# Experts' first layer 12 blocks ahead of the second, one root for two layer norms, and a new order of the work before the experts

## The diff under test

The lead LAG goes from 9 to 12 blocks, and with it the ring of gelu results (RING = LAG + 2). In the experts, `shares_turned` moves from block 4 to block 8, `shares(0)` from 6 to 10, and the turn of the residual from block 4 to block 11. ScalarE's `shares_out` moves from block 3 to block 8.

The norm of the block's input (L4) and the first norm inside it (L5) follow each other on the same rows. Before, L5 took its own statistics from the normalised rows `x1`. Now its root is worked out from the variance of L4: with v' = v / (v + e), v' + e = (v (1 + e) + e*e) / (v + e), so the product of both roots is (v (1 + e) + e*e) ** -0.5; the rows are taken from `h`. VectorE makes one small operation (`vare5`) in place of two on the statistics, and GpSimd one power in place of an addition and a power.

All four lists have a new order; the diff shows TensorE's and ScalarE's from the second layer on, VectorE's and GpSimd's likewise.

```diff
-LAG = 9
+LAG = 12
...
 ORDER = {
     "tensor": """
...
-        scores1.0 scores1.1 turn3.2 turn3.3 weight1.0 proj1.1 oturn1.0 weight1.1 oproj1.0 scores1.2 oturn1.1 scores1.3
-        oproj1.1 weight1.2 keep_scores1_3.1 weight1.3 oturn1.2 keep_oturn1_1.1 oproj1.2 keep_oproj1_0.1 oturn1.3
-        keep_weight1_3.1 turn5.0 turn5.1 oproj1.3 proj2.0 keep_oproj1_3.1 turn5.2 scores2.0 turn5.3 scores2.1 proj2.1
-        turn2.0 turn2.1 scores2.2 weight2.0 scores2.3 turn2.2 oturn2.0 weight2.1 weight2.2 oturn2.1 oproj2.0 turn2.3
-        oproj2.1 oturn2.2 weight2.3 oproj2.2 turn6.0 oturn2.3 keep_oproj2_2.1 oproj2.3 keep_oproj2_3.1 keep_oturn2_1.1
-        keep_oproj2_2.1 keep_oturn2_2.1 turn6.1 keep_oturn2_1.1 turn6.2 keep_oturn2_3.2 turn6.3 logits.0 logits.1
-        logits.2 logits.3 keep_turn6_2.1 keep_logits_1.1
...
+        scores1.1 turn3.2 turn3.3 keep_scores1_0.1 proj1.1 weight1.0 scores1.2 oturn1.0 weight1.1 oproj1.0 scores1.3
+        oturn1.1 weight1.2 oproj1.1 weight1.3 oturn1.2 turn5.0 oproj1.2 turn5.1 oturn1.3 proj2.0 oproj1.3 scores2.0
+        turn5.2 turn5.3 scores2.1 proj2.1 turn2.0 scores2.2 scores2.3 turn2.1 weight2.0 weight2.1 oturn2.0 turn2.2
+        oproj2.0 oturn2.1 turn2.3 oproj2.1 weight2.2 weight2.3 oturn2.2 keep_weight2_2.1 keep_oturn2_1.1 oturn2.3
+        oproj2.2 oproj2.3 keep_oturn2_2.1 keep_oturn2_1.1 keep_oproj2_3.2 keep_oproj2_1.1 turn6.0 turn6.1
+        keep_oproj2_2.1 turn6.2 keep_oturn2_0.1 keep_oturn2_3.1 keep_oturn2_2.1 turn6.3 logits.0 logits.1 logits.2
+        logits.3
     """,
     "vector": """
...
-        weigh1.2 res1.1 weigh1.3 y5.0 norm1.2 x1.1 norm1.3 y5.1 res1.2 x1.2 res1.3 y5.2 x1.3 y5.3 softmax2.0
-        softmax2.1 softmax2.2 norm2.0 softmax2.3 norm2.1 norm2.2 res2.0 res2.1 y6.0 norm2.3 rparts.0 res2.2 y6.1
-        res2.3 y6.2 y6.3 low6.0 low6.1 low6.2 low6.3
...
+        weigh1.3 norm1.2 res1.1 y5.1 norm1.3 res1.2 y5.2 res1.3 y5.3 x1.0 x1.1 x1.2 softmax2.0 softmax2.1 rparts.0
+        softmax2.2 x1.3 softmax2.3 norm2.0 norm2.1 res2.0 res2.1 y6.0 norm2.2 norm2.3 y6.1 res2.2 res2.3 y6.2 y6.3
+        low6.0 low6.1 low6.2 low6.3
     """,
     "scalar": """
...
-        turn3_out.3 high1.0 proj1_out.1 oturn1_out.0 oturn1_out.1 erf1.2 erf1.3 high1.1 high1.2 high1.3 high2.0
-        high2.1 high2.2 oturn1_out.2 oturn1_out.3 turn5_out.0 turn5_out.1 proj2_out.0 turn5_out.2 high2.3 turn5_out.3
-        exp2.0 exp2.1 proj2_out.1 turn2_out.0 exp2.2 turn2_out.1 turn2_out.2 rready.0 oturn2_out.0 exp2.3 oturn2_out.1
-        turn2_out.3 oturn2_out.2 oturn2_out.3 high6.0 high6.1 high6.2 high6.3 logits_out.0 logits_out.1 logits_out.2
-        logits_out.3 gelu_set.0
...
+        high1.0 erf1.1 proj1_out.1 erf1.2 oturn1_out.0 gelu_set.0 erf1.3 oturn1_out.1 oturn1_out.2 turn5_out.0
+        turn5_out.1 high1.1 oturn1_out.3 rready.0 high1.2 proj2_out.0 turn5_out.2 turn5_out.3 exp2.0 proj2_out.1
+        turn2_out.0 exp2.1 high1.3 turn2_out.1 high2.0 high2.1 exp2.2 oturn2_out.0 exp2.3 high2.2 oturn2_out.1
+        turn2_out.2 turn2_out.3 oturn2_out.2 oturn2_out.3 high6.0 high6.1 high6.2 high2.3 high6.3 logits_out.0
+        logits_out.1 logits_out.2 logits_out.3
     """,
     "gpsimd": """
...
-        rstd5.3 clear.0 low1.1 low1.2 low1.3 low2.0 low2.1 low2.2 low2.3 hx.0 rstd6.0 rstd6.1 hx.1 hx.2 rstd6.2 hx.3
-        rstd6.3 second.0
...
+        low1.0 low1.1 low1.2 low1.3 low2.0 low2.1 rstd6.0 low2.2 rstd6.1 hx.0 rstd6.2 rstd6.3 low2.3 hx.1 hx.2
+        second.0 hx.3 clear.0
     """,
 }
...
-        SCALED = (L1, L3, L4, L5, L6)
+        SCALED = (L1, L3, L5, L4, L6)
...
+            def root_again(i):
+                pool.wait_ge(*after(L5, "mv", i))
+                nc.gpsimd.tensor_tensor(rstd5[:, i:i + 1], vare5[:, i:i + 1], halfneg[:, :], ALU.pow
+                                        ).then_inc(LN[i]["rstd"], 1)
...
-                if j == 4:
+                if j == 8:
                     shares_turned()
+                if j == 10:
+                    shares(0)
+                if j == LAG - 1:
                     for i in range(T):
                         residual_turned(i)
-                if j == 6:
-                    shares(0)
...
-                if j == 3:
+                if j == 8:
                     shares_out()
...
-                g, b = (0, 1) if L == L5 else (2, 3)
-                nc.vector.scalar_tensor_tensor(y[:, i, 0:D], x1[:, i, :], mv[:, i, 0:1], gains[:, g, :],
+                src, root, g, b = (h, rstd5, 0, 1) if L == L5 else (x1, rstd, 2, 3)
+                nc.vector.scalar_tensor_tensor(y[:, i, 0:D], src[:, i, :], mv[:, i, 0:1], gains[:, g, :],
                                                ALU.subtract, ALU.mult).then_inc(vector_own, own_v.one())
...
-                nc.vector.scalar_tensor_tensor(y[:, i, 0:D], y[:, i, 0:D], rstd[:, i:i + 1], gains[:, b, :],
+                nc.vector.scalar_tensor_tensor(y[:, i, 0:D], y[:, i, 0:D], root[:, i:i + 1], gains[:, b, :],
                                                ALU.mult, ALU.add).then_inc(LN[i]["y"], 1)
...
                 ln_stats(L, i, stream)
+                if L == L4:
+                    variance_again(i)
+
+            def variance_again(i):
...
+                dve.wait_ge(*after(L4, "mv", i))
+                nc.vector.tensor_scalar(vare5[:, i:i + 1], mv[:, i, 1:2], 1.0 + EPS_LN, EPS_LN * EPS_LN, ALU.mult, ALU.add
+                                        ).then_inc(LN[i]["mv"], 1)
 
             def second_stream(i):
-
                 ln_apply(L4, h, x1, i)
-                dve.wait_ge(*after(L4, "y", i))
-                ln_stats(L5, i, x1)
```

More of the change, by code:

```diff
@@ L58 @@
     "tensor": """
[L59 to L63, removed]
@@ L69 @@
-        keep_oproj2_2.1 keep_oturn2_2.1 turn6.1 keep_oturn2_1.1 turn6.2 keep_oturn2_3.2 turn6.3 logits.0 logits.1
-        logits.2 logits.3 keep_turn6_2.1 keep_logits_1.1
+        qk0.0 turn1.2 turn1.3 scores0.0 val0.0 val0.1 turn0.0 scores0.1 quant.0 qk0.1 weight0.0 val0.2 val0.3 turn0.1
+        oturn0.0 scores0.2 scores0.3 weight0.1 turn0.2 oproj0.0 oturn0.1 weight0.2 oproj0.1 oturn0.2 turn0.3 oproj0.2
+        rturn.0 rturn.1 weight0.3 up.0 up.1 keep_up_0.1 oturn0.3 oproj0.3 keep_oturn0_2.1 rturn.2 up.2 keep_up_2.1
@@ new lines @@
+        keep_oturn0_3.1 keep_up_0.1 keep_up_1.2 hturn.0 hturn.1 rturn.3 down.0 down.1 up.3 keep_hturn_0.1
+        keep_down_0.1 turn3.0 keep_up_3.2 keep_hturn_1.1 turn3.1 proj1.0 hturn.2 hturn.3 down.2 down.3 scores1.0
+        scores1.1 turn3.2 turn3.3 keep_scores1_0.1 proj1.1 weight1.0 scores1.2 oturn1.0 weight1.1 oproj1.0 scores1.3
+        oturn1.1 weight1.2 oproj1.1 weight1.3 oturn1.2 turn5.0 oproj1.2 turn5.1 oturn1.3 proj2.0 oproj1.3 scores2.0
+        turn5.2 turn5.3 scores2.1 proj2.1 turn2.0 scores2.2 scores2.3 turn2.1 weight2.0 weight2.1 oturn2.0 turn2.2
@@ L71 @@
+        oproj2.0 oturn2.1 turn2.3 oproj2.1 weight2.2 weight2.3 oturn2.2 keep_weight2_2.1 keep_oturn2_1.1 oturn2.3
+        oproj2.2 oproj2.3 keep_oturn2_2.1 keep_oturn2_1.1 keep_oproj2_3.2 keep_oproj2_1.1 turn6.0 turn6.1
+        keep_oproj2_2.1 turn6.2 keep_oturn2_0.1 keep_oturn2_3.1 keep_oturn2_2.1 turn6.3 logits.0 logits.1 logits.2
+        logits.3
     """,
     "vector": """
-        masks.0 qk0_out.0 softmax0.0 val0_out.0 val0_out.1 softmax0.1 qk0_out.1 mean.0 val0_out.2 ternary.0 norm0.0
@@ L79 @@
-        softmax2.1 softmax2.2 norm2.0 softmax2.3 norm2.1 norm2.2 res2.0 res2.1 y6.0 norm2.3 rparts.0 res2.2 y6.1
-        res2.3 y6.2 y6.3 low6.0 low6.1 low6.2 low6.3
+        masks.0 qk0_out.0 softmax0.0 val0_out.0 val0_out.1 mean.0 softmax0.1 qk0_out.1 ternary.0 norm0.0 val0_out.2
+        val0_out.3 softmax0.2 softmax0.3 norm0.1 res0.0 rows.0 norm0.2 scale1.0 res0.1 rows.1 int1.0 scale1.1 int1.1
+        res0.2 rows.2 norm0.3 scale1.2 gated.0 gated.1 root2.0 int1.2 root2.1 res0.3 rows.3 scale2.0 scale2.1 scale1.3
@@ new lines @@
+        int2.0 int2.1 int1.3 gated.2 res_f.0 res_f.1 y3.0 gated.3 y3.1 root2.2 root2.3 scale2.2 scale2.3 int2.2 int2.3
+        proj1_out.0 res_f.2 res_f.3 y3.2 y3.3 weigh1.0 weigh1.1 proj1_out.1 norm1.0 weigh1.2 norm1.1 res1.0 y5.0
+        weigh1.3 norm1.2 res1.1 y5.1 norm1.3 res1.2 y5.2 res1.3 y5.3 x1.0 x1.1 x1.2 softmax2.0 softmax2.1 rparts.0
+        softmax2.2 x1.3 softmax2.3 norm2.0 norm2.1 res2.0 res2.1 y6.0 norm2.2 norm2.3 y6.1 res2.2 res2.3 y6.2 y6.3
+        low6.0 low6.1 low6.2 low6.3
@@ L81 @@
     """,
     "scalar": """
[L83 to L87, removed]
@@ L88 @@
-        turn3_out.3 high1.0 proj1_out.1 oturn1_out.0 oturn1_out.1 erf1.2 erf1.3 high1.1 high1.2 high1.3 high2.0
-        high2.1 high2.2 oturn1_out.2 oturn1_out.3 turn5_out.0 turn5_out.1 proj2_out.0 turn5_out.2 high2.3 turn5_out.3
-        exp2.0 exp2.1 proj2_out.1 turn2_out.0 exp2.2 turn2_out.1 turn2_out.2 rready.0 oturn2_out.0 exp2.3 oturn2_out.1
-        turn2_out.3 oturn2_out.2 oturn2_out.3 high6.0 high6.1 high6.2 high6.3 logits_out.0 logits_out.1 logits_out.2
-        logits_out.3 gelu_set.0
```

(21 more changed lines are left out.)

## The computation

```python
h = tokens(x)                                   # patches @ W + positions
h = h + L0_attn(layernorm(h))                   # causal softmax attention, 12 heads of 64
h = h + L0_ffn(layernorm(h))                    # ternary weights, rows rounded to 8 bits
h = h + L1_attn(layernorm(h))                   # erf attention with rotary positions, 12 heads of 16
h = h + L1_ffn(layernorm(h))                    # the block below

# L1_ffn, x = layernorm(h) as it comes in
def _layernorm(x, g, b):
    m = jnp.mean(x, axis=-1, keepdims=True)
    v = jnp.var(x, axis=-1, keepdims=True)
    return (x - m) * jax.lax.rsqrt(v + LN_EPS) * g + b
x = x + _attention(_layernorm(x, ln1_g, ln1_b), Wqkv, Wproj)
x = x + _moe(_layernorm(x, ln2_g, ln2_b), Wrouter, W1, W2)
# _moe: best 2 of 8 experts by x @ Wrouter, softmax over the two, and for every expert
#   h = gelu(x @ W1e); acc = acc + we_e * (h @ W2e)      W1e 192x768, W2e 768x192
```

## Baseline

| | |
|---|---|
| time, median of 3 | 232.53 us (232.24 to 233.66) |
| profiled execution, time | 231.74 us |
| its span, slowest core (core 1) | 229.9 us, granted clock 0.978 |
| its span, fastest core (core 6) | 225.0 us, granted clock 1.000 |
| PE busy | 213.8 us, 93% |
| DVE / ACT / POOL busy | 158.3 / 122.2 / 102.3 us |
| chain that ended last | PE 73%, DVE 11%, issue 6%, ACT 4%, POOL 3%, DMA 3% |

### Profiler output for the unedited kernel

How to read it: one execution, slowest core, us unless ns; L and a number is a source line. 1 busy time by engine, 2 the same in 40 slices (tenths; PEclk the granted TensorE clock), 3 DMA queues, 4 the chain that set the end, 5 groups by cost and what they waited for, 6 DMA issues and landing times.

```text
span 229.9 us, 4682 instructions; the slowest of 8 cores (225.0 to 229.9 us)
## 1 busy us (share of the span) xinstructions
PE 213.8 (93%) x1770; PEld 193.2 (84%) x1770; DVE 158.3 (69%) x371; ACT 122.2 (53%) x267; POOL 102.3 (45%) x135
## 2 busy tenths in 40 slices
PE   8989899999974888899999999989999999999993
PEld 8869479679953676698898999879999999999993
DVE  0065462599899798636976546875499997996782
ACT  2001428616572556501946848325589788886562
POOL 8535100005217171207533099631089997992000
PEclk9999999999999799979999999997999999999999
DMA  6999999800000000001400006510001562300001
GB/s 130 272 262 333 152 317 196 347 5 4 0 1 1 3 0 0 4 0 62 180 0 0 3 0 241 199 46 0 1 3 24 216 240 93 149 6 0 0 3 40
DMA packets 6718, 20.30 MB, mean 88 GB/s; under 512 B 1343, under 2 KB 3151, under 8 KB 6376
## 3 DMA queue, kind: packets, MB, share of 16 engines
q1 hardware_dynamic: 5880, 18.58, 25.7%
q0 software_dynamic: 384, 0.84, 2.0%
q10 hardware_dynamic: 432, 0.59, 1.0%
HBM read 19.78 MB, written 0.23 MB: 87 GB/s over the span
## 4 chain that ended last, share of the span: by engine, by line
PE 73%; DVE 11%; issue 6%; ACT 4%; POOL 3%; DMA 3%; DVEq 0%; ACTq 0%; POOLq 0%
PE ps L791 14%; PE ps L513 6%; PE ps L514 5%; PE ps L659 4%; PE ps L517 3%; PE ps L518 3%; PE ps L800 3%; PE ps L720 3%; PE ps L801 3%; PE ps L807 3%; PE ps L805 3%; PE ps L806 3%; PE ps L492 3%; DMA xp<-in_x_dram 3%; PE ps L576 2%
## 5 line engine op out<-in xcount | busy, mean ns | idle before, releaser
L448 POOL TENSOR_TENSOR e1l<-est,e1h 128x768 fp32r<-128x768 f32 x16 | 30.5, 1924 | 39.2 <-ACT e1h L963 39.1
L1407 DVE TENSOR_TENSOR gl<-graw,gh 128x296 fp32r<-128x296 f32 x48 | 38.6, 805 | 5.0 <-ACT gh L1048 4.7
L791 PE MATMUL ps<-xT,e1h 128*128 128x296 f32 x144 | 35.4, 310 | 0.0
L791 PE MATMUL ps<-xT,e1l 128*128 128x296 f32 x96 | 28.3, 307 | 0.0
L1048 ACT CAST gh<-graw 128x296 fp32r<-128x296 f32 x48 | 21.1, 439 | 10.1 <-DVE graw L1400 5.6
L791 PEld LDWEIGHTS ps<-xT,e1h 128*128 128x128 f32 x144 | 25.7, 197 | 0.0
L513 PE MATMUL ps<-xf,w 128*128 128x148 f32 x108 | 23.8, 304 | 1.0 <-ACT xf L848 1.0
L1400 DVE TENSOR_TENSOR graw<-graw,ps 128x296 f32<-128x296 f32 x48 | 21.6, 453 | 4.4 <-PE ps L817 4.4
L1042 ACT ACTIVATE graw<-ps 128x296 f32<-128x296 f32 x48 | 19.9, 415 | 6.5 <-PE ps L791 6.0
L514 PE MATMUL ps<-xf,w 128*128 128x148 f32 x108 | 23.3, 299 | 0.0
L513 PEld LDWEIGHTS ps<-xf,w 128*128 128x128 f32 x108 | 18.0, 200 | 1.3 <-ACT xf L848 1.3
(11 more groups left out here) (200 smaller groups left out, 511.8 us busy)
## 6 DMA issues: line engine op xcount, KB each, us to landing
est<-in_moe_dram SPq DMA_DIRECT2D x8, 768.0 KB, 5.3
est<-in_moe_dram SPq DMA_DIRECT2D x8, 576.0 KB, 7.0
w<-in_w_dram SPq DMA_DIRECT2D x1, 1152.0 KB, 11.3
win_in<-in_win_dram SPq DMA_DIRECT2D x1, 1024.0 KB, 11.4
w<-in_w_dram SPq DMA_DIRECT2D x5, 192.0 KB, 7.8
xp<-in_x_dram SPq DMA_DIRECT2D x3, 296.0 KB, 6.0
wtok<-in_wtok_dram ACTq DMA_DIRECT2D x3, 192.0 KB, 7.1
wo<-in_wo_dram SPq DMA_DIRECT2D x1, 576.0 KB, 17.7
```

Of the source, the lines that this page charges most:

```text
L448: nc.gpsimd.tensor_tensor(e1l[:, c, :], raw, e1h[:, c, :].bitcast(F32), ALU.subtract).then_inc(W["el"], 1)
L791: mm = nc.tensor.matmul(ps[:, 2 + j % 4, 0:N], wt, xT[:, k, :], start=(n == 0), stop=(n == 4))
L1407: nc.vector.tensor_tensor(gl[:, j % 3, :], graw[:, j % RING, :], gh[:, j % 3, :].bitcast(F32), ALU.subtract).then_inc(X["gl"], 1)
```

## Measured

New time over old: 1.0473, so slower.

The changed kernel takes 243.88 us, median of 5 runs (242.42 to 245.42), against 232.53 us for the kernel before: a ratio of 1.0473 with a 95% interval of 1.0395 to 1.0551. It is slower by about 11 us. One run of the kernel before (252.29 us) was disturbed and is left out of the ratio.

The account below looks back on a forecast made before the run. The prediction took the kernel to be bound by TensorE, busy for 93% of the span. It summed 232.5 + 0.2 - 2.0 + 0.2 = 230.9, and with some low clock spared said 230.6 us, range 227.8 to 233.0.

Parts of the forecast that it names:

- The expert stretch: Expert matmuls: they follow one another without a gap, so the lead of 12 removes nothing that sets the end; 0.
- a tail: End of the experts: three more blocks wait for VectorE, 0.2 us added.
- The gain ahead of the experts: Between the two attentions: 4.0 us of ScalarE's weight casts move behind the output copy; half, 2.0 us, comes back.
- less low clock: Ahead of the experts: a shorter chain spares some low clock, taking the forecast from 230.9 to 230.6 us.
- the other stages: Stages outside the stretch between the two attentions: about as many fillers as before, so 0.
- GpSimd's low half between two roots: Last norm, between its first two tiles' roots: two GpSimd operations of 1.14 us, of which 0.2 us shows.
- The strongest way to the slow side: Last norm: GpSimd's 2.3 us hold up VectorE, TensorE falls to low clock, about 235 us; slower by over 1%: 0.13.

Follow-up runs that it names:

- e1h: Not a run but a name in the code: the line on which ScalarE casts the weights of an expert.

## Afterwards

### Why the prediction was wrong

**The main cause.** The changed kernel takes 243.88 us instead of 232.53 us because ScalarE stands still four times, 15.1 us in all, ahead of the casts of the weights of experts 4 to 7. Each cast writes one of four slots for expert weights. The slots are released by second-layer matmuls that the lead of 12 blocks puts three blocks later, while the casts kept their place in ScalarE's list. Behind each wait stand the gelus and high parts that TensorE needs next. With only the casts moved three blocks later in that list, the same kernel took 229.91 us.

**The expert stretch, put at 0, plus 0.2 us for a tail.** "A longer lead of 12 blocks removes nothing there that sets the end", the prediction said, and so counted the lead as free. This is the step that failed. It was true that TensorE had no gap to win back in the expert stretch. It did not follow that the lead is free: it also decides when a slot, written for the next expert, is read for the last time. The expert stretch went from 74.1 to 91.55 us. Of these 17.4 us TensorE was idle for about 11 us, waiting for the low parts of products. Most of the rest is slower work: after a first idle time of 2.51 us five first-layer matmuls took 1.23 us instead of 0.68 us, and from 175 to 205 us the granted clock of the slowest core was 0.83 to 0.86 where the kernel before had 1.00, which makes about 5 us. The lead of 12, put into the kernel before with only the later turns of shares and residual, gave 250.58 us, and the same 91.55 us for the experts. The page before shows no wait at these casts. The code shows the margin: the cast of expert 4 stands in block 14 and waits for the second-layer matmuls of block 5, which came in block 5 + 9 = 14, with nothing to spare. So does the trace before: ScalarE's step just ahead of that cast waited 0.32 us for the same matmuls.

The Trainium skill, in Perfetto Trace Analysis, section Optimization Strategy, says that the same gap repeating on the engine that should be saturated can mean that there isn't enough room for the next tile. This trace agrees in part: TensorE's gaps of 2.5 us come once for each of experts 4 to 7, each of which waits for one of four slots. But four slots were enough: with the casts moved and the same slots these gaps were gone (229.91 us).

**The gain ahead of the experts, put at 2.0 us, with 0.3 us for less low clock.** The direction was right and the size too small: it measured 5.1 us (start of the experts 148.9 against 154.05 us). With the lead back at 9 and the rest of the change kept, the kernel took 227.19 us, 2.35% less than before (ratio 0.9765, 0.9722 to 0.9808). The prediction looked for the gain only in one stretch, the one with 4.0 us of casts between the erf attention and the attention of the experts' block, and put the other stages at 0. The stretch between the last scores of the one and the first scores of the other became 1.25 us shorter. The erf attention ahead of it gave 1.5 us, and the work ahead of that, which also had a new order, 2.0 us: the first scores of the erf attention started at 88.4 instead of 90.4 us. So the stages put at 0 gave more than the one that was counted. How much belongs to the shared root and how much to the order was not separated by a run and stays open.

**GpSimd's low half between two roots, put at 0.2 us.** The part was read too large: it is one operation of each of two sizes, and between the roots they took 0.59 and 0.99 us, not twice 1.14 us. VectorE's only wait for a root there is 0.2 us, as in the kernel before, and from the last output projection to the experts the time went from 5.9 to 5.6 us. So nothing of this term shows. The strongest way to the slow side, about 235 us by that wait, is not what happened: the experts started earlier on each of the eight cores, by 3.2 to 7.2 us, and the loss lies entirely behind that point.

**The range, 227.8 to 233.0 us.** The prediction named no case in which the expert stretch becomes much longer. Without the four waits, at lead 12, the kernel takes 229.91 us. That this is near the predicted 230.6 us is luck, by errors of opposite sign: the gain ahead of the experts was about 3 us larger than put, and the later slots cost about 3 us there.

### What to carry to other kernels

When a pipeline's depth is changed, list every wait on the stage that became later, and look at what stands behind that wait in the waiting engine's list. A wait whose margin was zero costs nothing in the profile before and can become a stall in every round; if the work behind it feeds the very stage that it waits for, the saturated engine runs dry. Here moving the waiting step by the same three blocks gave back 14 us, and leaving the depth alone 16.7 us.

### What the runs showed of the hardware

**A short stall costs more than its length.** TensorE was idle for 11 us in these experts, in four stalls of 2.5 us and some short ones. On the slowest core the granted clock was 0.99 from 170 to 175 us, and then 0.83, 0.83 and 0.86 in the three stretches of 10 us from 175 to 205 us: means of full clock and of the lower level, 1.2 GHz, to which it fell after three of the four stalls. That is about 5 us more. With the lead back at 9 and the rest of the change kept both were gone: the experts took 74.45 us instead of 91.55 us.

**VectorE next to GpSimd.** The subtraction of line 1421 takes 0.46 us when GpSimd is idle. When ScalarE's list started again it took 1.53 us, beside two GpSimd operations of 3.83 us together that were already under way. Where the subtraction started first, 0.12 us ahead of a GpSimd operation, it took 0.48 us. Timeline after, core 5:

```profile
166.53 0.48 DVE L1421 TENSOR_TENSOR gl<-graw,gh 128x296 fp32r<-128x296 f32 x1
166.65 1.24 POOL L461 TENSOR_TENSOR e<-est,e 128x384 fp32r<-128x384 f32 x1
...
168.03 0.46 DVE L1421 TENSOR_TENSOR gl<-graw,gh 128x296 fp32r<-128x296 f32 x1
...
171.94 3.83 POOL L455 TENSOR_TENSOR e1l<-est,e1h 128x768 fp32r<-128x768 f32 x2 [4.04 <-ACT e1h L971]
```

So ScalarE's cast, once released, starts a GpSimd operation that holds up the product TensorE is waiting for, by about 1.1 us each time. The Trainium skill, in SBUF — State Buffer, section Who interferes with whom, says that a VectorE instruction with two inputs in SBUF contends with a GpSimd instruction that reads SBUF; this trace agrees.

**A third clock.** In the profiled execution with the later casts, cores 0 and 1 ran nearly all of the experts at a granted clock of 0.81, with 68 matmuls in 10 us instead of 76 and 0.76 us for five of them instead of 0.68 us, while the other six cores were at 1.00 from 160 us on. Stretch of core 1:

```profile
180.00:190.00 10.00, 10.00 (x68) 10.00 (x67) 8.48 (x14) 7.94 (x19) 7.88 (x7) 0.81 0.45 142
```

Their experts took 80.1 and 79.9 us against 75.9 to 77.5 us on the others, although they had none of the waits for GpSimd, and they were the slowest cores. The Trainium skill, in TensorE: Matmul & The Clock Gate, section Seeing it yourself, names a limiter that takes the whole die to 13/16 of the clock when three of its cores run dense matmuls. The value fits 0.81. That cores 2 and 3 of the same die had 0.99 over the span does not fit "the whole die", and that no core of the other five profiled executions has this level, with all eight cores on the same matmuls and stretches of 10 us at 1.00, does not fit the condition; here the measurement decides.
